# Softmax normalised at the out projection's scaling, and the last step of K's rotation on GpSimd

**Profile.** The page is one execution under the profiler, slowest core; times in us unless marked ns, Lnnn a source line. Parts: engine busy times, 40 slices in busy tenths (PEclk is TensorE's granted clock), DMA queues, the critical chain, the costliest instruction groups (busy, mean ns, idle before and its releaser), DMA issues.

```text
span 329.3 us, 4565 instructions; the slowest of 8 cores (318.2 to 329.3 us)
## 1 busy us (share of the span) xinstructions
PE 261.5 (79%) x1382; PEld 213.4 (65%) x1382; DVE 269.4 (82%) x426; ACT 160.9 (49%) x300; POOL 197.9 (60%) x159
## 2 busy tenths in 40 slices
PE   0584879996999897899889799988593977165995
PEld 0573759675889586778868678876471856133883
DVE  0669987889869979888997997997899948689574
ACT  1246705754645865554676455665232634303541
POOL 0007466798369898587799884968269428910000
PEclk9999959998799999899999979999869879855999
DMA  7999276779538947984964874499641198992000
GB/s 174 285 309 312 85 212 118 238 188 221 184 96 221 237 134 99 278 295 84 283 197 117 212 218 132 114 237 257 228 128 32 48 281 222 350 331 111 2 0 32
DMA packets 29512, 60.12 MB, mean 183 GB/s; under 512 B 3504, under 2 KB 4016, under 8 KB 29488
## 3 DMA queue, kind: packets, MB, share of 16 engines
q1 hardware_dynamic: 29488, 59.83, 64.7%
HBM read 55.36 MB, written 0.26 MB: 169 GB/s over the span
## 4 chain that ended last, share of the span: by engine, by line
PE 32%; DVE 26%; DMA 14%; POOL 14%; issue 10%; SPq 2%; ACT 0%; DVEq 0%; POOLq 0%; ACTq 0%
DMA wmod<-in_wmod 4%; PE ps L1221 4%; DMA wmod_early<-in_wmod 4%; DMA wmod_late<-in_wmod 3%; PE ps L1222 3%; DMA w_int<-in_wq 3%; POOL k_raw L507 3%; PE ps L1306 3%; POOL k_swap L506 2%; POOL q_raw L520 2%; DVE pT_lo L882 2%; PE ps L1320 2%; PE ps L1322 2%; PE ps L1321 2%; DVE k_raw L816 2%
## 5 line engine op out<-in xcount | busy, mean ns | idle before, releaser
L527 POOL TENSOR_TENSOR acc<-acc,o_scaled 128x512 f32<-128x512 f32 x28 | 39.9, 1423 | 0.9
L492 POOL TENSOR_SCALAR probs<-probs,row_recip 128x256 f32<-128x256 f32 (+3 forms) x32 | 28.1, 882 | 19.5 <-DVE row_recip L877 19.4
L1273 PE MATMUL ps<-wv_hi,hT_hi 128*128 128x256 f32 x128 | 37.2, 290 | 0.3 <-DVE pT_lo L882 0.3
L1274 PE MATMUL ps<-wv_lo,hT_hi 128*128 128x256 f32 x128 | 36.9, 288 | 0.0
L1275 PE MATMUL ps<-wv_hi,hT_lo 128*128 128x256 f32 x128 | 36.8, 288 | 0.0
L816 DVE SCALAR_TENSOR_TENSOR k_raw<-ps,s_k,k_raw 128x512 f32<-128x512 f32 x48 | 35.7, 744 | 1.1 <-PE ps L1246 0.6
L1306 PE MATMUL ps<-ident,probs 128*128 128x128 f32 x160 | 28.5, 308 | 8.7 <-DVE v_lo L828 3.7
L1245 PE MATMUL ps<-hT_hi,wk 128*128 128x512 f32 x64 | 30.4, 476 | 4.6 <-POOL hT_lo L532 2.3
L671 ACT CAST pT_hi<-ps 128x512 fp32r<-128x512 f32 (+1 forms) x48 | 24.0, 514 | 19.8 <-PE ps L1306 19.6
L871 DVE TENSOR_REDUCE neg_max<-ps 128x1 f32<-128x256 f32 (+3 forms) x32 | 25.7, 815 | 5.8 <-PE ps L1297 5.7
L663 ACT ACTIVATE probs<-ps,neg_max 128x256 f32<-128x256 f32 (+3 forms) x32 | 25.3, 791 | 10.0 <-DVE neg_max L871 9.9
(11 more groups left out here) (146 smaller groups left out, 766.8 us busy)
## 6 DMA issues: line engine op xcount, KB each, us to landing
w_int<-in_wq SPq DMA_DIRECT2D x32, 256.0 KB, 5.8
s_q<-in_sq SPq DMA_DIRECT2D x32, 256.0 KB, 6.9
w_int<-in_wo SPq DMA_DIRECT2D x32, 256.0 KB, 7.5
s_o<-in_so SPq DMA_DIRECT2D x28, 256.0 KB, 6.2
k_swap<-k_raw SPq DMA_DIRECT2D x32, 128.0 KB, 2.4
raw_in_h<-in_ffn SPq DMA_DIRECT2D x5, 768.0 KB, 14.4
x_all<-in_x SPq DMA_DIRECT2D x2, 1024.0 KB, 10.7
wmod<-in_wmod SPq DMA_DIRECT2D x4, 512.0 KB, 11.0
```

Source lines behind the costliest of these rows:

```text
L492: pool.tensor_scalar(probs_view(s), probs_view(s), row_recip[:, s:s + 1], 1.0, ALU.mult, ALU.mult)\
L527: pool.tensor_tensor(acc[:, :], acc[:, :], o_scaled[:, n % 2, :], ALU.add).then_inc(o_added, 1)
L1273: pe.matmul(to, hT_hi[:, kt, t], wv_hi[:, kt, :], start=(kt == 0), stop=False)
L1274: pe.matmul(to, hT_hi[:, kt, t], wv_lo[:, kt, :], start=False, stop=False)
```

**Old kernel.**

| | before |
|---|---|
| time, median of 3 | 329.05 us |
| profiled execution, span of core 2 (slowest) | 329.3 us |
| spans of the eight cores | 318.2 to 329.3 us |
| PE busy | 261.5 us (79%) |
| DVE busy | 269.4 us (82%) |
| ACT busy | 160.9 us (49%) |
| POOL busy | 197.9 us (60%) |
| DMA, mean rate | 183 GB/s |

**Reference program.**

```python
mod = (silu(c) @ wmod).reshape(1, 6, 1, -1)          # sa, ca, ga, sb, cb, gb; ga and gb kept at 0.25 or more in size
h = layernorm(x) * (1 + ca) + sa                     # x is 1024 x 512
q, k, v = dequant(h, qw_q), dequant(h, qw_k), dequant(h, qw_v)   # (int - 8) * scale per 128 rows
q, k = rope(q), rope(k)                              # 32 query heads, 8 K/V heads, head size 128
scores = where(causal, q @ k.T / sqrt(128), min)
ctx = softmax(scores) @ v                            # softmax in float32
x = x + ga * dequant(ctx, qw_o)
h = layernorm(x) * (1 + cb) + sb
x = x + gb * ((silu(h @ Wg.T) * (h @ Wu.T)) @ Wd.T)  # inner size 1792
```

**Modification.** The probabilities are no longer multiplied by the reciprocal of their row sum: `norm` (GpSimd, four times a group) and `reciprocal` of each tile go, and a transpose `T` waits for the exponential alone. The row sums are instead brought to the layout of the out projection, one row for a token and one column for a head: `spread` on GpSimd, a small matmul `R` on TensorE (between the transposes T4 and T5), and one reciprocal on VectorE. `o_scale` multiplies by it in the same instruction as by the scale. `R` writes PSUM bank 2, where the scores of tile 1 lie otherwise, outside the ring. Two small reductions at the start (`picks`) make its constants. `k_add` moves from VectorE's list to GpSimd's, right behind `k_rotate` of the same half.

```diff
...
-TENSOR_PERIOD = ("Q0 S0 S1 K0 Q1 K1 K2 K3 PV Q2 S2 K4 O0 K5 O1 K6 Q3 T0 S3 T1 K7 O2 V0 T2 O3 V1 T3 V2 MOD0 QT T4 V3 T5 "
+TENSOR_PERIOD = ("Q0 S0 S1 K0 Q1 K1 K2 K3 PV Q2 S2 K4 O0 K5 O1 K6 Q3 T0 S3 T1 K7 O2 V0 T2 O3 V1 T3 V2 MOD0 QT T4 R V3 T5 "
-                "hq_low v_low0 q_scale0 q_scale1 k_sum5 q_scale2 k_sum6 q_scale3 k_sum7 q_rope v_low1 k_add0 k_add1 "
-                "v_low2 q_low v_low3")
-VECTOR_PERIOD = ("q_scale0 min0 min1 q_scale1 k_sum1 recip0 weigh_a0 k_sum2 weigh_a1 recip1 k_sum3 weigh_b0 weigh_a2 "
+                "hq_low v_low0 q_scale0 q_scale1 k_sum5 q_scale2 k_sum6 q_scale3 k_sum7 q_rope v_low1 "
+                "v_low2 q_low v_low3 picks")
+VECTOR_PERIOD = ("q_scale0 min0 min1 q_scale1 k_sum1 weigh_a0 k_sum2 weigh_a1 k_sum3 weigh_b0 weigh_a2 "
-                 "weigh_b3 recip2 min3 k_sum7 k_add0 turn_low1 recip3 o_scale2 q_rope v_low0 turn_low2 o_scale3 v_low1 "
-                 "turn_low3 mod_copy0 q_low k_add1 turn_low4 turn_low5 mod_copy1 v_low2 v_low3")
+                 "weigh_b3 min3 k_sum7 turn_low1 o_scale2 q_rope v_low0 turn_low2 o_scale3 v_low1 "
+                 "turn_low3 mod_copy0 q_low turn_low4 recip turn_low5 mod_copy1 v_low2 v_low3")
-POOL_START = ("ones zero_acc h_low0 wv_scale h_low2 wv_low h_low4 h_low6 k_rotate0 q_add1 q_add2 q_add3 k_rotate1 k_low0 "
+POOL_START = ("ones zero_acc h_low0 wv_scale h_low2 wv_low h_low4 h_low6 k_rotate0 k_add0 q_add1 q_add2 q_add3 k_rotate1 k_add1 k_low0 "
-POOL_PERIOD = ("wv_scale q_add1 norm0 wv_low norm1 q_add2 k_rotate0 o_add0 norm2 q_add3 o_add1 norm3 k_low0 k_rotate1 "
+POOL_PERIOD = ("wv_scale q_add1 wv_low q_add2 k_rotate0 k_add0 o_add0 q_add3 o_add1 k_low0 k_rotate1 k_add1 spread "
-TENSOR_LAST = ("S0 S1 PV S2 S3 T0 T1 O0 O1 T2 T3 T4 T5 O2 O3 last_PV MOD2 last_O0 last_O1 last_O2 last_O3 HT MOD3 GU0 "
+TENSOR_LAST = ("S0 S1 PV S2 S3 T0 T1 O0 O1 T2 T3 T4 T5 R O2 O3 last_PV MOD2 last_O0 last_O1 last_O2 last_O3 HT MOD3 GU0 "
-VECTOR_LAST = ("min0 gate0 gate1 gate2 min1 gate3 recip0 recip1 min2 ctx_low min3 recip2 turn_low0 turn_low1 o_scale0 "
-               "recip3 o_scale1 weigh_c0 turn_low2 turn_low3 turn_low4 turn_low5 weigh_c1 o_scale2 weigh_c2 o_scale3 "
+VECTOR_LAST = ("min0 gate0 gate1 gate2 min1 gate3 min2 ctx_low min3 turn_low0 turn_low1 o_scale0 "
+               "o_scale1 weigh_c0 turn_low2 turn_low3 turn_low4 turn_low5 weigh_c1 recip o_scale2 weigh_c2 o_scale3 "
...
-POOL_LAST = "norm0 norm1 norm2 norm3 o_add0 so_gate0 o_add1 so_gate1 o_add2 so_gate2 o_add3 so_gate3 base last_o_add"
+POOL_LAST = "spread o_add0 so_gate0 o_add1 so_gate1 o_add2 so_gate2 o_add3 so_gate3 base last_o_add"
...
-        neg_max, row_sum, row_recip = sbuf("neg_max", [P, QTILES]), sbuf("row_sum", [P, QTILES]), sbuf("row_recip", [P, QTILES])
+        neg_max, row_sum, token_recip = sbuf("neg_max", [P, QTILES]), sbuf("row_sum", [P, QTILES]), sbuf("token_recip", [P, 2, HPG])
+        pick_token, pick_head, sums_spread = sbuf("pick_token", [P, QTOK]), sbuf("pick_head", [P, HPG]), sbuf("sums_spread", [P, P])
+        token_sums = ps[:, 2, 0:HPG]
...
         def _(pool):
-            def norm(g, s):
-                pool.wait_ge(recip_ready, QTILES * g + s + 1)
-                pool.tensor_scalar(probs_view(s), probs_view(s), row_recip[:, s:s + 1], 1.0, ALU.mult, ALU.mult)\
-                    .then_inc(norm_done, 1)
+            def spread(g):
+                pool.wait_ge(exp_done, QTILES * (g + 1))
+                if g == 0:
+                    pool.wait_ge(picks_ready, 2)
+                else:
+                    pool.wait_ge(token_sums_ready, g)
+                pool.tensor_tensor(sums_spread[:, :].rearrange("p (s q) -> p s q", s=QTILES),
+                                   pick_token[:, :].unsqueeze(1).to_broadcast([P, QTILES, QTOK]),
+                                   row_sum[:, :].unsqueeze(2).to_broadcast([P, QTILES, QTOK]), ALU.mult)\
+                    .then_inc(sums_spread_done, 1)
             def wv_scale(p):
...
+            def k_add(g, b):
+                n = NB * g + b
+                pool.wait_ge(k_sined, n + 1)
+                pool.wait_ge(k_cosed, n + 1)
+                pool.tensor_tensor(k_raw[:, b, :], k_raw[:, b, :], k_swap[:, b, :], ALU.add).then_inc(k_roped, 1)
             def k_low(g, b):
...
+                    act.wait_ge(sums_spread_done, g)
                 act.activation(probs_view(s), scores_view(s), ACT.Exp, bias=neg_max[:, s:s + 1], scale=-1.0,
...
-            def k_add(g, b):
-                n = NB * g + b
-                dve.wait_ge(k_sined, n + 1)
-                dve.wait_ge(k_cosed, n + 1)
-                dve.tensor_tensor(k_raw[:, b, :], k_raw[:, b, :], k_swap[:, b, :], ALU.add).then_inc(k_roped, 1)
             def v_low(p, u):
...
-            def reciprocal(g, s):
-                dve.wait_ge(exp_done, QTILES * g + s + 1)
-                if g:
-                    dve.wait_ge(norm_done, QTILES * (g - 1) + s + 1)
-                dve.reciprocal(row_recip[:, s:s + 1], row_sum[:, s:s + 1]).then_inc(recip_ready, 1)
+            def reciprocal(g):
+                dve.wait_ge(token_sums_ready, g + 1)
+                dve.reciprocal(token_recip[:, g % 2, :], token_sums).then_inc(recip_ready, 1)
             def turn_low(g, k):
...
-                dve.tensor_tensor(o_scaled[:, n % 2, :], bank(("O", g, h)), s_o[:, n % 2, :], ALU.mult).then_inc(o_mult_done, 1)
+                dve.wait_ge(recip_ready, g + 1)
+                dve.scalar_tensor_tensor(out=o_scaled[:, n % 2, :], in0=bank(("O", g, h)), scalar=token_recip[:, g % 2, h:h + 1],
+                                         in1=s_o[:, n % 2, :], op0=ALU.mult, op1=ALU.mult).then_inc(o_mult_done, 1)
             def root(half, steps, at, std, std_at):
...
-                elif step == "k_add":
-                    k_add(0, n)
+                elif step == "picks":
+                    dve.wait_ge(consts_loaded, 48)
+                    dve.tensor_reduce(pick_token[:, :], ident[:, :].rearrange("p (h q) -> p q h", h=HPG), AX.X, ALU.add)\
+                        .then_inc(picks_ready, 1)
+                    dve.tensor_reduce(pick_head[:, :], ident[:, :].rearrange("p (h q) -> p h q", h=HPG), AX.X, ALU.add)\
+                        .then_inc(picks_ready, 1)
             def weigh_row(v, kt):
...
-                dve.tensor_tensor(to, bank(("O", NKV - 1, h)), s_q[:, h, :], ALU.mult).then_inc(o_mult_done, 1)
+                dve.wait_ge(recip_ready, NKV)
+                dve.scalar_tensor_tensor(out=to, in0=bank(("O", NKV - 1, h)), scalar=token_recip[:, (NKV - 1) % 2, h:h + 1],
+                                         in1=s_q[:, h, :], op0=ALU.mult, op1=ALU.mult).then_inc(o_mult_done, 1)
             def last_sum(n):
...
+                if s == 1 and g:
+                    pe.wait_ge(recip_ready, g)
...
-                pe.wait_ge(norm_done, QTILES * g + s + 1)
+                pe.wait_ge(exp_done, QTILES * g + s + 1)
+            def sums_by_token(g):
+                pe.wait_ge(sums_spread_done, g + 1)
+                pe.matmul(token_sums, sums_spread[:, :], pick_head[:, :], start=True, stop=True).then_inc(token_sums_ready, 1)
             def context(g):
...
```

More of the change, by code:

```diff
@@ L150, in tensor_last @@
     for kind, n in steps(TENSOR_LAST):
-        if kind in ("S", "T"):
+        if kind in ("S", "T", "R"):
             order.append((kind, NKV - 1, n))
@@ L162 @@
 ORDER = tensor_start() + [x for g in range(NKV - 1) for x in tensor_period(g)] + tensor_last()
-RING_USES = [x for x in ORDER if x[0] not in ("scale", "shift", "S", "PV", "DN")]
+RING_USES = [x for x in ORDER if x[0] not in ("scale", "shift", "S", "R", "PV", "DN")]
 RING_NO = {use: n for n, use in enumerate(RING_USES)}
@@ L279, in build @@
             sem(n) for n in ("q_scaled", "q_added", "q_roped", "q_hi_done", "q_lo_done"))
-        min_ready, exp_done, recip_ready, norm_done = (sem(n) for n in ("min_ready", "exp_done", "recip_ready", "norm_done"))
+        min_ready, exp_done, picks_ready, sums_spread_done, token_sums_ready, recip_ready = (
+            sem(n) for n in ("min_ready", "exp_done", "picks_ready", "sums_spread_done", "token_sums_ready", "recip_ready"))
         pT_hi_done, pT_lo_done = sem("pT_hi_done"), sem("pT_lo_done")
@@ L552, in _ @@
                     k_rotate(0, n)
+                elif step == "k_add":
+                    k_add(0, n)
                 elif step == "k_low":
@@ L562, in _ @@
                 for step, n in steps(POOL_PERIOD):
-                    if step == "norm":
-                        norm(g, n)
+                    if step == "spread":
+                        spread(g)
                     elif step == "o_add" and g:
@@ L568, in _ @@
                         k_rotate(g + 1, n)
+                    elif step == "k_add":
+                        k_add(g + 1, n)
                     elif step == "k_low":
@@ L579, in _ @@
             for step, n in steps(POOL_LAST):
-                if step == "norm":
-                    norm(NKV - 1, n)
```

(10 more changed lines are left out.)

**Forecast.** Busy time alone promised a gain, but TensorE's fixed order, waiting at R, was taken to decide: five periods at about 1.5 us make 7.5, the end about cancels, 329 + 6 to 7. Predicted 335.0 us, range 324 to 341.

**After the run.** The edit cost 4.6% of the run time.

The kernel became slower: 345.3 us, the median of four runs (341.6 to 347.56), against 329.05 us. The ratio is 1.0455, with a 95% interval of 1.0389 to 1.052.

A forecast was written before the change was run, and what follows sets the result against it.

The forecast's parts named there:

- Slower, because of the order: On TensorE, R between T4 and T5 waits for GpSimd's spread, queued behind k_rotate1 and k_add1; slower given 0.62.
- What one group loses: At a period's end, Q1 starts about 4.9 us after the rotation's end, not 2.45: some 2.4 us later.
- take about 3 us more by the spacing of such matmuls: On TensorE behind R, T5, Q0, S0, S1 and K0 need about 3 us before Q1 starts.
- How many groups lose: Not all periods grow; five at about 1.5 us make 7.5 us.
- a smaller loss where VectorE was late anyway: In periods where VectorE was late already, the loss is nearer 1 us.
- none where a load of weights hides it in the period before the last: In the period before the last, a load of the modulation weights hides the loss.
- an end that comes out even: In the last periods and the tail, additions saved and R's cost about cancel.
- The strongest way to the other side: Lighter VectorE feeds the swap earlier, R never waits, seven periods gain 1.3 us each: 320 us; faster given 0.25.
- the gain that busy time promised: VectorE loses 25.7 us of K additions and most reciprocals; GpSimd trades 28.1 us of normalising for additions and spreads.

**Why the prediction was right in its direction and too small.**

**The main cause.** The kernel became slower, by 4.55%, because TensorE runs its work in a fixed order and the new small matmul for the row sums, placed between the last two transposes of a group, waits for a GpSimd step (the spread of the row sums) that stands in GpSimd's list behind K's second rotation and addition, and so behind a DMA. TensorE stood 17.8 us at it in six stops on the slowest core (13.7 to 22.0 us on the eight), and its granted clock in the 4 us behind each of these six was 0.50 to 0.57 of full speed. With that one GpSimd step moved ahead of the rotation, and nothing else, the kernel took 325.4 us instead of 345.3; before the change it was 329.05.

**Slower, because of the order: right.** The prediction named this matmul, the step it waits for, and the rotation, addition and spread between. The trace after shows them in that order, with the durations used (1.26 to 1.28 us each for the products and the addition, 0.40 us for the spread).

**What one group loses: the term that was mis-sized.** The prediction had the second Q tile of the next group start 2.4 us later, counted from the rotation, and counted a loss of 1.5 us for a period. In a group that had gone without other waits before, it started 8.82 us after the rotation's start instead of 4.98 (on the slowest core of each kernel): 3.8 us later. The step that failed is that the last transpose, the first Q tile, two score tiles and a K tile "take about 3 us more by the spacing of such matmuls": that spacing was read where TensorE had not stopped. After 3.00 us of standing it got 0.57 of its clock for 4 us, and these tiles took from 178.96 to 183.22, 4.3 us. Filling the stop with needless matmuls, with the spread as late as before, brought the clock behind it back to 1.00, the context product forward by 1.5 us a group, and the time from 345.3 to 335.7 us (by the ratios 2.6%, 8.6 us). That is four tenths to a half of the 19.9 us that came back with the early spread. How much of it was the clock's part of the loss stays open, as the filled kernel's clock over the group periods, 0.97, was also above the 0.94 of the kernel before.

**How many groups lose: about right.** The prediction counted five periods at 1.5 us, 7.5 us, and gave three discounts: a smaller loss where VectorE was late anyway, none where a load of weights hides it in the period before the last, and an end that comes out even. On the mean of eight cores the section from K's second rotation to the next group's first, which holds the matmul, grew by 2.0, 2.2, 3.4 and 2.7 us in the first four groups and by 0.7 and 0.4 us in the next two, 11.4 us in all; what follows the last rotation grew by 0.9 us. So the discounts came about as said, and what was too small was the loss in the groups that do lose: 2.6 us on average and not 1.5.

**The slowest core: a term that was missing.** The sum went from a loss per period straight to the slowest core's time. The mean of the eight cores rose by 10.8 us in the profiled executions, the slowest by 13.7, and the median time by 16.2. With the spread between the rotation and the addition the mean over all executions was 324.5 us, near the 322.5 before the change, and the kernel still took 338.65 us: ratio 1.0245.

**The strongest way to the other side** (the swap lands sooner, so the matmul never waits) did not occur: the section that holds the swap stayed at 84.5 and 84.2 us, and the matmul waited in six or seven groups on every core. But the gain that busy time promised is real, and only needed the wait away: 1.6% under the kernel before (1.0 to 2.1%) once the spread stands early. Neither half gained by itself. With the normalisation moved and K's additions left on VectorE the early spread gave a ratio of 1.001; with the additions moved and the probabilities still normalised on GpSimd, 1.0081. GpSimd was then busy for 216.5 us, and VectorE waited 8.9 us for it ahead of Q's rotation (1.2 us before). That this wait is what ate the gain was not isolated.

**What stays open.** The eight spans lie further apart after (321.5 to 343.0 us) than before (318.2 to 329.3), and which core is the slowest changes from run to run; what spreads them wasn't tried. Nor was it isolated how much of the 1.6% gain comes from VectorE's and GpSimd's additions no longer running into each other.

**What to carry to other kernels.**

A cheap step added to an in-order engine costs what its producer's queue costs. Before placing it, find where its input's producer stands in its own list and what that list waits for; put the producer behind its true inputs (here the exponentials) and not behind unrelated work. A stop of TensorE is to be priced with the tiles behind it at the lower clock, read from a place in the trace where it did stop (here 4.3 us instead of 3). And where the slowest of several cores is timed, a loss on the mean is not yet the loss in time.

**What the runs showed of the hardware that was not expected.**

Needless matmuls in a stop of about 3 us made the changed kernel 9.6 us faster: the granted clock over the group periods of the slowest core was 0.89 in the changed kernel and 0.97 with them (0.94 before the change).

K's addition (two operands in SBUF) took between 0.68 and 3.56 us on VectorE on the slowest core before the change, beside 1.26 to 1.53 us for all sixteen on GpSimd after it. What ran on GpSimd meanwhile tells the two ends apart. Of the 128 additions on the eight cores, the 14 that had no GpSimd operation beside them took 0.67 to 0.69 us; the other 114, with one beside them for about half of their time or more, took 0.91 to 3.57 us. One with GpSimd idle, and one of the longest:

```profile
83.26 0.68 DVE L823 TENSOR_TENSOR k_raw<-k_raw,k_swap 128x512 f32<-128x512 f32 x1
...
184.05 3.56 DVE L823 TENSOR_TENSOR k_raw<-k_raw,k_swap 128x512 f32<-128x512 f32 x1
```

With the normalising gone from GpSimd and the additions still on VectorE, the mean of the 128 fell from 1.45 to 1.21 us. The Trainium skill names contention between GpSimd and VectorE instructions with two SBUF inputs ("GPSIMD Engine Reference", section "Specifications"); these durations agree with that.
